# Row sums of one group of embedding tables moved from VectorE to TensorE, with a new order of the work around them

### What does this kernel compute?

```python
e = jnp.stack([tbl_0[ids[:, 0]], ..., tbl_38[ids[:, 38]]], axis=1)   # 512 x 39 x 64
s = jnp.sum(e, axis=-1)
z = s[:, _ROW] * s[:, _COL]                        # the upper triangle, 741 pairs
h = jnp.concatenate([z, dense_ctx], axis=1)        # 757 wide
h = jnp.maximum(h @ W_top1 + b_top1, 0.0)          # 512
h = jnp.maximum(h @ W_top2 + b_top2, 0.0)          # 256
y = h @ W_top3
```

### What does the change do?

The tables of group 4 (the fifth) are stored turned, a row's 64 values along the partitions, with the first half of the rows on partitions 0 to 63 and the second on 64 to 127. TensorE sums 128 columns of such a table against two columns of ones and zeros (`sum_on_pe`, five products for each of the four fields), and ScalarE copies the 40 columns of sums to where VectorE wrote them. Chunk 1 of tiles 0 and 1 is turned and multiplied tile by tile; the large-field products of those tiles are made for each tile alone. ScalarE copies the first turned chunk ahead of its sums of gathered rows, all four lists of tasks are ordered anew, and 63 filler products become 43.

```diff
@@ host: tables
+                if g == TURNED:
+                    piece.append(t.reshape(2, cols[f] * P // 2, D).transpose(0, 2, 1).reshape(P, cols[f] * P // 2))
+                else:
                     piece.append(t.reshape(cols[f], P, D).transpose(1, 0, 2).reshape(P, cols[f] * D))
@@ ScalarE
+            def copy_rows():
+                f0, n = groups[TURNED]
+                c = cols[f0]
+                act.wait_ge(parts_zeroed, 1)
+                act.wait_ge(rows_on_pe, n)
+                nc.scalar.copy(parts[:, f0:f0 + n, 0:c], SUMS[:, ROWS0:ROWS0 + n * c].rearrange("p (f c) -> p f c", c=c)).then_inc(rows_copied, 1)
...
             copy_sums(3)
             make_mask(6)
+            copy_turned(0, z_t[:, 0, :], B)
+            make_mask(7)
+            copy_rows()
+            copy_turned(1, z_t[:, 1, 0:P], P)
             sum_big(1, 0, 1)
-            make_mask(7)
-            copy_turned(0, z_t[:, 0, :], B)
-            sum_big(1, 1, 4)
             copy_sums(4)
-            copy_turned(1, z_t[:, 1, 0:2 * P], 2 * P)
-            copy_turned(2, z_t[:, 2, 0:2 * P], 2 * P)
             copy_sums(5)
-            copy_turned(3, z_t[:, 1, 2 * P:B], 2 * P)
-            copy_turned(4, z_t[:, 3, 0:2 * P], 2 * P)
+            sum_big(1, 1, len(STEPS))
+            copy_turned(2, z_t[:, 1, 2 * P:B], 2 * P)
+            copy_turned(3, z_t[:, 1, P:2 * P], P)
+            copy_turned(4, z_t[:, 2, 0:2 * P], 2 * P)
@@ VectorE
             cross(ALL, early, 2)
-            sum_rows(4, 0)
             cross(ALL, early, 3)
-            within(ALL, early, 0, FRONT).then_inc(early_rows, 1)
-            sum_rows(4, 1)
+            within(ALL, early, 0, FRONT).then_inc(pairs_made, 1)
+            sum_rows(5, 0)
+            bigs_among(0)
+            sum_rows(5, 1)
+            big_front(0)
             split_mid(4)
+            split_mid(5)
             split_low(4)
-            sum_rows(5, 0)
+            split_low(5)
             mask_picked(4)
...
             mask_picked(5)
+            late_group(4)
+            late_group(5)
             sum_rows(6, 0)
-            cross(LATE, late, 4)
             sum_rows(6, 1)
...
+            big_front(1)
+            bigs_among(1)
             split_mid(6)
+            early_group(4)
             split_low(6)
+            early_group(5)
+            mask_picked(6)
             sum_rows(7, 0)
...
+            early_group(6)
+            late_group(6)
             mask_picked(7)
+            late_group(7)
+            early_group(7)
+            split_b2()
             sum_big(2)
@@ TensorE
+            def sum_on_pe(h, j, copied):
+                f = fields_of(TURNED, h)[j]
+                half = cols[f] // 2
+                x = (f - groups[TURNED][0]) * cols[f]
+                sums_f = SUMS[:, ROWS0 + x:ROWS0 + x + cols[f]].rearrange("p (h c) -> p c h", h=2)
+                pe.wait_ge(vec_in, 16)
+                pe.wait_ge(table_in[TURNED][h], 16)
+                pe.wait_ge(s_copied, copied)
+                for c in range(half):
+                    a = col0[f] * D + c * P
+                    i = nc.tensor.matmul(sums_f[:, c, :], table[:, a:a + P], vec[:, V_HALF:V_HALF + 2],
+                                         start=True, stop=True)
+                i.then_inc(rows_on_pe, 1)
...
+            sum_on_pe(0, 0, 2)
+            pick(3)
...
+            sum_on_pe(0, 1, 4)
+            pe.wait_ge(pairs_made, 1)
+            turn(0, [(t, 0) for t in range(TILES)])
             spread_cols(7)
-            fill(3)
-            pe.wait_ge(early_rows, 1)
-            turn(0, [(t, 0) for t in range(TILES)])
-            pe.wait_ge(onehot_made, halves(NG))
-            fill(3, low[NB1 - 1])
+            sum_on_pe(1, 0, 4)
+            sum_on_pe(1, 1, 4)
+            pe.wait_ge(pairs_made, 3)
+            turn(1, [(0, 1)])
             layer1_front(0, 1)
             pick(4)
             layer1_front(1, 2)
             add_up(4)
-            layer1_front(2, NB1)
...
             pick(5)
+            layer1_front(2, 3)
             add_up(5)
+            layer1_front(3, 4)
+            layer1_chunk(1, False, 0, 0, 1, 2)
+            pe.wait_ge(pairs_made, 5)
+            turn(2, [(2, 1), (3, 1)])
+            layer1_chunk(1, False, 1, 0, 1, 2)
+            layer1_chunk(1, True, 0, 2, 4, 3)
+            pe.wait_ge(pairs_made, 6)
+            turn(3, [(1, 1)])
...
```

More of the change, by code:

```diff
@@ L29 @@
 FIVE = 5
+TURNED = 4
+ROWS0 = 64
 STEPS = ((0, 5), (5, 7), (7, 9), (9, 10))
@@ L95, in build @@
     (early, _), (late, _) = pair_rows(groups, NS, NBIG)
+    assert all(cols[f] == cols[groups[TURNED][0]] for f in range(groups[TURNED][0], sum(groups[TURNED]))) and cols[groups[TURNED][0]] % 2 == 0
     assert early["end"] == late["end"] <= KPAD and early["big", "front"] == late["cross", 4] >= P
@@ L101, in build @@
     V_B2 = V_B1 + NB1
+    V_HALF = V_B2 + 2
     HIGH0 = SLOTS * P
@@ L129, in build @@
         w2_s = sb("w2_s", [P, NB1, N2], f32)
-        vec = sb("vec", [P, V_B2 + 2], f32)
+        vec = sb("vec", [P, V_HALF + 2], f32)
         ident = sb("ident", [P, P], f32)
@@ L161, in build @@
         col_spread, mask_made = sem("col_spread"), sem("mask_made")
+        rows_on_pe, rows_copied = sem("rows_on_pe"), sem("rows_copied")
         rows_summed, rest_made, parts_made = sem("rows_summed"), sem("rest_made"), sem("parts_made")
@@ L193, in build @@
             reduces.append((reduces[-1] if reduces else 0)
-                           + sum(len(runs(fields_of(g, h))) for h in (0, 1)))
+                           + (0 if g == TURNED else sum(len(runs(fields_of(g, h))) for h in (0, 1))))
         def slot(c, is_late):
@@ L321, in _ @@
             onehots(1)
-            onehots(2)
+            make_onehot(2, 0)
             make_mask(0)
-            onehots(3)
+            make_onehot(2, 1)
             make_mask(1)
+            make_onehot(3, 0)
+            make_mask(2)
             copy_sums(0)
-            make_mask(2)
+            make_onehot(3, 1)
+            make_mask(3)
+            make_onehot(4, 0)
             copy_dense()
-            onehots(4)
+            make_onehot(4, 1)
+            copy_sums(1)
             make_onehot(5, 0)
-            copy_sums(1)
+            make_mask(4)
@@ L352, in _ @@
             copy_sums(6)
-            copy_turned(5, z_t[:, 2, 2 * P:B], 2 * P)
+            copy_turned(5, z_t[:, 3, 0:2 * P], 2 * P)
             copy_sums(7)
             copy_turned(6, z_t[:, 4, 0:2 * P], 2 * P)
[L356 to L367, removed]
+            copy_turned(7, z_t[:, 2, 2 * P:B], 2 * P)
+            copy_turned(8, z_t[:, 5, 0:2 * P], 2 * P)
+            relu1(0, 0, 0, 2 * P)
+            relu1(0, 1, 0, 2 * P)
+            copy_tile(9, 2, 3, 6)
+            relu1(0, 2, 0, 2 * P)
+            relu1(0, 3, 0, 2 * P)
+            relu1(1, 0, 2 * P, 3 * P)
+            relu1(1, 1, 2 * P, 3 * P)
@@ L369, in _ @@
+            relu1(1, 2, 2 * P, 3 * P)
+            relu1(1, 3, 2 * P, 3 * P)
+            copy_tile(10, 3, 3, 5)
+            copy_tile(11, 3, 5, 6)
+            relu1(2, 0, 3 * P, 4 * P)
+            relu1(2, 1, 3 * P, 4 * P)
+            relu1(2, 2, 3 * P, 4 * P)
+            relu1(2, 3, 3 * P, 4 * P)
         @block.vector
@@ L415, in split_mid @@
                 whole, lead = upper(g, 0)
-                dve.wait_ge(rows_summed, reduces[g])
+                if g == TURNED:
+                    dve.wait_ge(rows_copied, 1)
+                else:
+                    dve.wait_ge(rows_summed, reduces[g])
                 nc.vector.tensor_tensor(upper(g, 1)[0], whole, lead, ALU.subtract).then_inc(rest_made, 1)
@@ L433, in _ @@
             ALL, EARLY, LATE = slice(0, TILES), slice(0, 2), slice(2, TILES)
+            WITHIN = {5: (4, 6), 6: (6, 7)}
             def block_of(t, a, n, m):
@@ L460, in within, with big_front, bigs_among, early_group @@
                 return diagonals(t, at, ("within", a), groups[a][0], GROUP, b - a)
-            def big_early(g):
-                f0, n = groups[g]
-                return outer(EARLY, early["big", g], NS, NBIG, f0, n)
+            def big_front(t):
+                dve.wait_ge(big_summed[t], 1)
+                dve.wait_ge(s_copied, FRONT)
+                outer(slice(t, t + 1), early["big", "front"], NS, NBIG, 0, groups[FRONT][0]).then_inc(pairs_made, 1)
+            def bigs_among(t):
+                dve.wait_ge(big_summed[t], 1)
+                outer(slice(t, t + 1), early["mid"], NS + FIVE, NBIG - FIVE, NS, FIVE)
+                diagonals(slice(t, t + 1), early, ("fives",), NS, FIVE, 2).then_inc(pairs_made, 1)
+            def early_group(g):
+                f0, n = groups[g]
+                for t in (0, 1):
+                    dve.wait_ge(big_summed[t], 1)
+                cross(EARLY, early, g)
+                if g in WITHIN:
+                    within(EARLY, early, *WITHIN[g])
+                outer(EARLY, early["big", g], NS, NBIG, f0, n).then_inc(pairs_made, 1)
+            def late_group(g):
```

(246 more changed lines are left out.)

14 lines of the change are left out of this document (3 added, 11 removed).

### What did one profiled run look like?

The page is one execution under the profiler, slowest core; times in us unless marked ns, Lnnn a source line. Parts: engine busy times, 40 slices in busy tenths (PEclk is TensorE's granted clock), DMA queues, the critical chain, the costliest instruction groups (busy, mean ns, idle before and its releaser), DMA issues. The chain is left out here.

```text
span 67.5 us, 1038 instructions
## 1 busy us (share of the span) xinstructions
PE 61.5 (91%) x330; PEld 34.2 (51%) x330; DVE 42.1 (62%) x119; ACT 32.2 (48%) x76; POOL 39.5 (59%) x46
## 2 busy tenths in 40 slices
PE   3998799999999999919998989999999999999960
PEld 1322122322233233504327846678888998996930
DVE  1002598899999469990999999838963054321320
ACT  0703999989999765495211212113255642010600
POOL 6078778678688688687687788687688600000000
PEclk9999999999999999999999999999999999999999
DMA  0989999999999999999999992111101010000000
GB/s 0 210 279 349 363 391 420 387 376 389 374 395 398 380 374 385 393 377 374 358 384 375 361 298 60 19 33 35 19 19 39 19 19 0 0 0 0 0 0 1
DMA packets 6762, 14.60 MB, mean 216 GB/s; under 512 B 1891, under 2 KB 2534, under 8 KB 6758
## 3 DMA queue, kind: packets, MB, share of 16 engines
q1 hardware_dynamic: 5046, 13.21, 53.6%
q0 software_dynamic: 1280, 1.31, 7.1%
q10 hardware_dynamic: 432, 0.03, 0.4%
HBM read 14.55 MB, written 0.00 MB: 216 GB/s over the span
## 5 line engine op out<-in xcount | busy, mean ns | idle before, releaser
L257 POOL DMA_INDIRECT rows_b<-in_big_table,idx x40 | 38.4, 959 | 13.6 <-issue 11.9
L656 PE MATMUL bank<-z_t,w_s 128*128 128x256 f32 (+2 forms) x112 | 24.0, 357 | 1.7 <-ACT z_t L303 1.7
L406 DVE TENSOR_REDUCE parts<-table 128x20 f32<-128x1280 f32 (+2 forms) x15 | 20.2, 1347 | 2.6 <-DMA table<-in_small_tables 2.5
L617 PE MATMUL bank<-filler 128*128 128x512 bf16 x63 | 19.4, 421 | 1.1 <-DVE filler L371 1.1
L656 PEld LDWEIGHTS bank<-z_t,w_s 128*128 128x128 f32 x112 | 16.9, 190 | 4.7 <-issue 3.6
L271 ACT ACTIVATE onehot<-bank 128x1024 bf16<-128x1024 f32 (+1 forms) x15 | 14.0, 1015 | 2.8 <-PE bank L601 2.8
L617 PEld LDWEIGHTS bank<-filler 128*128 128x128 bf16 x63 | 5.0, 104 | 8.8 <-issue 6.2
L303 ACT COPY z_t<-bank 128x256 f32<-128x256 f32 (+1 forms) x8 | 3.2, 395 | 9.6 <-PE bank L652 9.6
L710 PE MATMUL bank<-w_s,h 128*128 128x256 f32 x32 | 7.6, 381 | 0.0
L430 DVE TENSOR_TENSOR masked<-bank,col_mask 128x512 bf16<-128x512 f32 (+1 forms) x8 | 5.5, 686 | 3.2 <-PE bank L628 1.6
L443 DVE TENSOR_TENSOR z<-s 128x128 f32<-128x128 f32 (+11 forms) x23 | 6.0, 273 | 1.8 <-ACT s L285 1.6
(11 more groups left out here) (34 smaller groups left out, 30.9 us busy)
## 6 DMA issues: line engine op xcount, KB each, us to landing
table<-in_small_tables SPq DMA_DIRECT2D x9, 640.0 KB, 13.0
w_s<-in_w SPq DMA_DIRECT2D x11, 256.0 KB, 14.3
table<-in_small_tables SPq DMA_DIRECT2D x5, 512.0 KB, 7.5
rows_b<-in_big_table,idx POOLq DMA_INDIRECT x40, 5.5
w_s<-in_w SPq DMA_DIRECT2D x1, 512.0 KB
ids_s<-in_ids_rep SPq DMA_DIRECT2D x3, 128.0 KB, 6.7
table<-in_small_tables SPq DMA_DIRECT2D x1, 320.0 KB, 16.8
tail<-in_tail_rows SPq DMA_DIRECT2D x1, 256.0 KB, 12.3
```

The source lines that it names most:

```text
L257: nc.gpsimd.indirect_dma_start(rows_b[:, t, f, :], None, big_tables[f], bass.IndirectOffsetOnAxis(ap=idx[:, i:i + 1], axis=0)).then_inc(ga ...
L406: nc.vector.tensor_reduce(parts[:, f:f + n, 0:c], src, AX.X, ALU.add).then_inc(rows_summed, 1)
L617: nc.tensor.matmul(into[:, :], filler[:, :], filler[:, :].unsqueeze(1).broadcast_to([P, B // P, P]), start=True, stop=True)
L656: w = nc.tensor.matmul(low[n][:, a:b], w1_s[:, slot(c, is_late), n * P:(n + 1) * P], z_t[:, c, a:b], start=c == 0, stop=last, skip_group_c ...
```

### What were the times without the change?

| | |
|---|---|
| time, median of 3 (lowest, highest) | 68.98 us (68.75, 69.34) |
| profiled execution: its own time, its span | 69.45 us, 67.5 us |
| PE, busy | 61.5 us, 91% |
| DVE, busy | 42.1 us, 62% |
| POOL, busy | 39.5 us, 59% |
| ACT, busy | 32.2 us, 48% |
| granted TensorE clock, mean | 0.999 of full speed |
| DMA | 14.60 MB, mean 216 GB/s |

### Faster or slower?

Change in run time: +8.4%.

The kernel after takes 74.89 us (74.51 to 75.77, four runs) against 68.87 us before; the ratio is 1.084, 95% interval 1.077 to 1.092. The profiled execution took 74.97 us, its span is 73.1 us. One of the four runs (75.77 us) had a mean clock of 0.885 where the others had 0.906 to 0.907, and the ratio is that of the other three.

What follows compares the result with a forecast made beforehand. It took TensorE's layer-1 start and the gaps before 40.52 us to set the end, with VectorE the limit ahead of that. 68.98 less about 1.2 us gave 67.8 us, range 66.4 to 69.3.

Steps and rivals of the forecast that it cites:

- replace 20 filler products and cost little: On TensorE: the 20 added two-column products take the place of 20 filler products and cost little.
- Forty passes of table sums: On TensorE: 20 float32 products of two passes each, an estimated 2.4 us, twice that at worst.
- VectorE's products, and the picks between them, are the limit ahead of layer 1: Before 40.52 us: TensorE idles 1.44 and 0.53 us while VectorE is busy 4.18 of 5.75 and 5.80 of 5.82 us.
- Two reduces off VectorE: Ahead of layer 1: two reduces of 1.48 us go; the first wide product starts at about 29.2 us, 1.2 us gained.
- The group-6 reduces come late: On VectorE: they stand behind two rounds of masking alternating with wide products, giving back part of VectorE's lead.
- the gaps behind that stay as large as before: On TensorE: one gap near tile 1's chunk and one near the last sums, about as much as before.
- The tail stays bound by TensorE: At the kernel's end: the last gather is reduced at 55.14 us, ahead of the last turn.
- the way to a slower kernel: Before 47 us: late group-6 reduces and tile 1 products make TensorE wait about 2 us more, 69.8 us; slower outcome 0.17.

### Why was the prediction wrong?

The main cause: with two-column table sums and few filler products on the way to layer 1, TensorE lost its clock. The granted clock was 1.2 GHz from 24.4 to 38.0 us, with the chain of table sums, picks and first layer-1 products inside. With 14 filler products put back among and ahead of the table sums the clock stayed at 2.4 GHz and the kernel took 70.97 us instead of 74.89: about 4 of the 6 us lost. The rest shows as a first layer-1 product that starts 1.29 us later than before even so (31.68 against 30.39 us), and longer waits of TensorE behind it.

- *The table sums "replace 20 filler products and cost little".* This is the step that failed. The replaced fillers were reckoned as TensorE's time alone, and the clock, which was full in the profile of before, was in no term of the sum. (The count was off too: 19 fillers are gone, 44 of 63 stay.) That busy time is no sign of a safe clock was shown in the kernel before: with 18 of its fillers replaced by two-column products the mean clock was 0.927, with the 18 left out 0.926, one run each, though TensorE was shown busy 2.00 us of 2.00 ahead of the fall with the former. The Trainium skill, *TensorE: Matmul & The Clock Gate*, section "What's actually happening", says that the half rate is the default and "activity releases the throttle". The rows show the two rates, at 0.50 and 1.00; which of them is the default no run here shows.
- *Forty passes of table sums for an estimated 2.4 us, twice that at worst.* The estimate was taken from bf16 products at 0.06 us each. Ten passes of the sums took 1.25 us at full clock, 0.125 us each, so forty would be 5.0 us, a little over the worst case; at the clock they got they took 7.9 us.
- *VectorE's products, and the picks between them, are the limit ahead of layer 1.* For the largest wait of the kernel before this was misread. Between 28.95 and 40.52 us TensorE idled 1.97 us, and 1.45 us of that end at the first layer-1 product, with ScalarE's copy of the first turned chunk. TensorE had turned that chunk by 28.30 us, and ScalarE copied it only behind its sums of gathered rows and a mask:

```profile
27.70 0.60 PE L652 MATMUL bank<-ident,z 128*128 128x128 f32 x4
27.91 0.26 ACT L296 ACTIVATE rows_b<-rows_b 128x64 f32<-128x64 f32 x1 [1.36 <-DMA rows_b<-in_big_table,idx]
...
29.12 0.66 ACT L279 ACTIVATE col_mask<-bank,vec 32x512 bf16<-32x512 f32 x1
29.69 0.56 ACT L303 COPY z_t<-bank 128x512 f32<-128x512 f32 x1
```

  The change moves that copy ahead of the sums of gathered rows. In the kernel with the 14 fillers put back it starts at 28.25 us, 0.04 us behind the turn, and takes 0.58 us; but the first layer-1 product now stands behind the table sums and the second turn too, until 31.68 us. That product placed right behind the first copy was not run.
- *Two reduces off VectorE bring the first layer-1 product from 30.39 to 29.2 us, 1.2 us gained.* With the clock held by the 14 fillers it started at 31.68 us. The same kernel with the two reduces put back on VectorE, and the table sums taken off TensorE, gives the price of the move; both are counted from the masking of group 2, which stands ahead of all of this. Without the reduces VectorE was done with the products that the second turn needs 0.93 us sooner, less than 2.96 us, as the forecast had said. But the table sums, with the fillers among them, stand ahead of the first layer-1 product on TensorE, and it started 0.53 us later. The times agree: 70.54 to 70.66 us with the reduces on VectorE and the clock whole, 70.97 us with the sums on TensorE. The move gained nothing.
- *The group-6 reduces come late and give part of the lead back; the gaps behind that stay as large as before.* The place was right: TensorE waits 0.65 us for tile 1's products, with the clock held. The size of the gaps was not: from the first layer-1 product to 48 us TensorE idles 1.32 us in all, where it idled 0.53 us before. The late reduces were named as the way to a slower kernel, with 2 us; moving them ahead brought back 0.6 us (70.97 to 70.38). The time of 69.8 us given for it was passed even with the clock held, and the fall of the clock was not named.
- *The tail stays bound by TensorE.* Right: the last gather was summed at 56.21 us, before the first layer-2 products at 60.23 us, and the shift of 5.57 us there is that of the span.

Open is what the rest of the new order would give: it was 1.3 to 1.8 us slower than before in every form tried here with the clock whole. Table sums placed elsewhere in TensorE's list were not tried.

### What carries over to other kernels?

In this kernel narrow products with the same busy time did not stand in for wide fillers. Before narrow work goes in where fillers stood, the clock belongs in the sum, with the price of everything that would run at half. After a change, the granted clock is read ahead of any busy share: here TensorE at half speed was shown busy 4.00 us of 4.00. A wait is put down to the engine that the row names, not to the busiest one beside it. And taking work off one engine gains nothing where the engine that takes it over has the next thing on the path to do.

### What did the runs show of the hardware?

- A float32 pass with 128 columns of weights and two columns of data took 0.125 us at 2.4 GHz and 0.22 to 0.23 us at 1.2 GHz. Most of that is weight load (in the kernel after, loads busy 7.7 us beside 7.9 us of passes), and the loads slow down with the clock too: one of these is shown at 0.19 us with the clock at 1.00 throughout and at 0.33 us at 0.50. The Trainium skill, *TensorE: Matmul & The Clock Gate*, section "LDWEIGHTS (loading the stationary operand)", gives the columns divided by 1.2 in ns, an estimated 107 ns here. The fillers' bf16 loads, at 0.10 us, are near that; for the float32 loads the rows show more, at either clock, and they decide.
- The kernel before let TensorE stand idle for 1.44 us from 28.95 us, after fillers, and kept its clock in that profile. The kernel with fillers among the first table sums but none among the last twenty passes lost it at 30.0 us, with no idle time in the two microseconds ahead.
- The fall need not be the same from run to run: that same kernel had mean clocks of 0.976 and 0.952, and the one with the reduces back on VectorE kept the clock in three of five runs. The kernel before is not safe from it either: in two of the fourteen runs beside the experiments its mean clock was 0.975, at 70.30 and 70.47 us.
- The first stage is not alike in time, even in kernels that differ only behind it: TensorE's ten first fillers took 3.74 us in the kernel with the reduces back on VectorE and 4.45 us in the one with the sums on TensorE and 14 fillers, and the masking of group 2 started at 19.93 and at 20.85 us in these two. Traces of single runs are compared from a common point behind it.
